# Moving the routing, the second mixture's units and the drains among the attention tiles of the final round

## The diff under test

The same steps are done, on the same data, by the same engines; their positions in slots b = 1 to 7 of the final round differ. The first ff chunk starts at position 9 and not 18, the second at 31 and not 39. The even chunk's fe steps stood at 42, 44, ... 56, 59 and 60; they stand at 32, 34, 37, 39, 42, 44, 49, 51, 54 and 55. The odd chunk's (of the batch before) stay at 1, 3, ... 15, 18 and 19. The drains stand at 2, 21, 40 and 56, before at 2, 18, 34 and 51. At a position that ff and the even chunk's fe share, ff's step now comes first.

```diff
+FE_APART = {32: "unit0", 34: "unit1", 37: "unit2", 39: "unit3", 42: "unit4", 44: "unit5", 49: "unit6", 51: "unit7", 54: "turn", 55: "out"}
...
-DRAINS_AT = {"plain": (2, 18, 34, 50), "late": (2, 27, 34, 50), "p4": (2, 30, 34, 61), "ff": (2, 18, 34, 51)}
+DRAINS_AT = {"plain": (2, 18, 34, 50), "late": (2, 27, 34, 50), "p4": (2, 30, 34, 61), "ff": (2, 21, 40, 56)}
...
-    def put_fe(into, base, c):
-        for off, step in FE_STEPS.items():
+    def put_fe(into, base, c, steps=FE_STEPS):
+        for off, step in steps.items():
             into.setdefault(base + off, []).append(("fe", c, step))
...
             drains[r, b] = DRAINS_AT["ff"]
             if b > 1:
                 put_fe(here, 1, 2 * b - 3)
-            put_fe(here, 42, 2 * b - 2)
             for h in range(2):
-                put(here, 18 + 21 * h, "ff", 2 * (b - 1) + h, FF_STEPS)
+                put(here, 9 + 22 * h, "ff", 2 * (b - 1) + h, FF_STEPS)
+
+            put_fe(here, 0, 2 * b - 2, FE_APART)
```

## What the kernel has to compute

```python
    t = t + _L3_attn_ref(_ln_t(t), ...)          # its final pass: softmax(q k) v, then out @ Wo + bo
    t = t + _L3_ffn_ref(_ln_t(t), ...)

def _L3_ffn_ref(x, Ins_tk, gate_w, expert_w, expert_b, gamma_w, beta_w, rmod_w):
...
    logits = xf @ gate_w + router_gamma
    probs = jax.nn.softmax(logits.astype(jnp.float32), axis=-1)
    rw, sel = jax.lax.top_k(probs, TOP_K)
    combine = jnp.sum(jax.nn.one_hot(sel, E, dtype=rw.dtype) * rw[..., None], axis=1)
...
    eo = jnp.einsum('nl,eld->end', xf, expert_w) + expert_b[:, None, :]
    mod = gam[:, None, None] * eo + bet[:, None, :]
    out = jnp.einsum('ne,end->nd', combine, mod)
```

## Baseline

| | |
|---|---|
| time, median of 3 runs | 4429.55 us (4428.67 to 4433.61) |
| profiled execution | 4429.56 us, span 4427.9 us, mean granted TensorE clock 0.991 |
| PE busy over the span | 4204.8 us, 95% |
| ACT busy | 3227.3 us, 73% |
| DVE busy | 2062.4 us, 47% |
| PE busy, 3500 to 3600 us (update rounds) | 99.77 us of 100 |
| PE busy, 3900 to 4000 us (final round) | 94.33 us of 100 |
| PE, ACT and DVE busy, 4300 to 4427 us (last slot's end and tail) | 93.13, 31.16, 79.42 us of 127 |

### One profiled run, no edit

One profiled execution on the slowest core, in us unless ns is written; L12 is line 12 of the kernel. 1 busy time (PEld: TensorE's weight loads), 2 busy tenths in 40 slices (PEclk: granted clock), 3 DMA queues, 4 the chain that ended last, 5 costly groups with the idle time before them and its releaser, 6 DMA issues.

```text
span 4427.9 us, 173242 instructions
## 1 busy us (share of the span) xinstructions
PE 4204.8 (95%) x78953; PEld 2382.7 (54%) x79000; DVE 2062.4 (47%) x4501; ACT 3227.3 (73%) x3613; POOL 414.7 (9%) x689
## 2 busy tenths in 40 slices
PE   6999999999999999999999999999999999999996
PEld 3555555555554444444555566666666665555552
DVE  5555444555446566564444454222222224455446
ACT  3878778777884333323888899999999997666761
POOL 1111111000000000000111111011011000000000
PEclk8999999999999999999999999999999999999998
DMA  5433333222232322322433344333333332222210
GB/s 143 121 120 110 104 91 115 79 72 70 77 80 42 68 60 70 69 64 51 126 111 100 106 122 120 94 98 96 99 97 98 94 104 70 63 63 64 66 54 13
DMA packets 173362, 383.27 MB, mean 87 GB/s; under 512 B 35384, under 2 KB 37450, under 8 KB 172044
## 3 DMA queue, kind: packets, MB, share of 16 engines
q1 hardware_dynamic: 133180, 256.72, 20.5%
q0 software_dynamic: 39440, 115.39, 10.0%
HBM read 251.65 MB, written 95.16 MB: 78 GB/s over the span
## 4 chain that ended last, share of the span: by engine, by line
PE 60%; ACT 27%; DVE 9%; issue 3%; DMA 0%; SPq 0%; POOL 0%; ACTq 0%; DVEq 0%
ACT ring L1030 26%; PE scores L872 17%; PE acc L889 14%; PE side L679 12%; PE scores L679 10%; PE acc L679 5%; DVE weights L1424 2%; PE acc L894 1%; DVE kc L1114 1%; DVE tmp L1116 0%; DVE kc L1113 0%; DVE gsm L1130 0%; ACT tmp L990 0%; ACT tmp L989 0%; DVE tq L1443 0%
## 5 line engine op out<-in xcount | busy, mean ns | idle before, releaser
L1030 ACT ACTIVATE ring<-scores 128x1024 f32<-128x1024 f32 x3072 | 2889.1, 1032 | 612.8 <-PE scores L872 607.6
L872 PE MATMUL scores<-ops 96*32 96x256 bf16 (+1 forms) x49152 | 1906.8, 275 | 77.3 <-ACT ring L1030 58.7
L889 PE MATMUL acc<-ring,vop 128*32 128x256 f32 x24576 | 1871.2, 380 | 1.7 <-issue 1.4
L872 PEld LDWEIGHTS scores<-ops 96*32 96x32 bf16 (+1 forms) x49152 | 1080.6, 96 | 1189.0 <-ACT ring L1030 940.2
L889 PEld LDWEIGHTS acc<-ring,vop 128*32 128x32 f32 x24576 | 715.0, 111 | 14.5 <-issue 2.1
L1443 DVE STREAM_TRANSPOSE tq<-acc 128x512 f32<-128x512 f32 x192 | 137.3, 715 | 902.6 <-PE acc L889 832.8
L1054 ACT ACTIVATE ring<-scores,spare 128x512 f32<-128x512 f32 x256 | 175.0, 687 | 493.3 <-PE scores L679 493.1
L679 PE MATMUL scores<-att,weights 128*128 128x512 f32 x1024 | 462.3, 594 | 6.7 <-DVE ring L1527 5.8
L679 PEld LDWEIGHTS scores<-att,weights 128*128 128x128 f32 x1024 | 192.4, 190 | 249.2 <-issue 239.5
L1527 DVE SCALAR_TENSOR_TENSOR ring<-scores,spare,ring 128x512 f32<-128x512 f32 x256 | 190.0, 749 | 283.0 <-ACT ring L1054 282.7
L594 POOL DMA_DIRECT2D att<-anorm x320 | 158.8, 502 | 1204.1 <-DVE anorm L1452 1200.8
(11 more groups left out here) (294 smaller groups left out, 2412.0 us busy)
## 6 DMA issues: line engine op xcount, KB each, us to landing
ops<-qp_scratch SPq DMA_DIRECT2D x672, 128.0 KB
ops<-kp_scratch SPq DMA_DIRECT2D x480, 128.0 KB
qp_scratch<-q_parts POOLq DMA_DIRECT2D x95, 384.0 KB, 3.9
ops<-gate_scratch SPq DMA_DIRECT2D x128, 256.0 KB
vop<-val_scratch SPq DMA_DIRECT2D x48, 512.0 KB, 3.4
vop<-ktok_scratch SPq DMA_DIRECT2D x48, 512.0 KB, 4.2
val_scratch<-vst POOLq DMA_DIRECT2D x94, 256.0 KB, 4.5
att<-anorm POOLq DMA_DIRECT2D x320, 64.0 KB, 2.7
```

Source lines behind the costliest of these rows:

```text
L872: ins = pe.matmul(into[c:c + 32, j * QW:(j + 1) * QW], k_op[g][0:K, j, kt * 128 + c:kt * 128 + c + 32], q_op[g][0:K, j, qq * QW:(qq + 1) * ...
L889: ins = pe.matmul(acc[hf][32 * j:32 * j + 2 * D, lo:lo + QW], v_op[g][:, kt, j, :], ring[:, w % RINGS, j * QW:(j + 1) * QW], start=(kt == ...
L1030: act.activation(vtile[:] if item is None else ring[:, w % RINGS, :], scores[n % 2][:], ACT.Exp, scale=ROUND_SCALE[r]).then_inc(probs_read ...
```

## Measured

Run time went down by 0.59%.

The changed kernel takes 4404.92 us (median of 6 runs, 4403.2 to 4406.82), against 4430.27 us before (6 runs); the ratio is 0.9941, with a 95% interval of 0.9931 to 0.9951. The forecast was 4406 us. The profiled execution took 4406.73 us, its span is 4405.0 us, 22.9 us shorter than before.

What follows compares the result with a forecast made beforehand. TensorE was taken to set the pace of the final round's seven last attention slots; waits falling from about 4.6 to 1.3 us a slot, 3.3 us in each of seven, 23 us in all, gave 4406 us, range 4396 to 4419.

Steps and rivals of the forecast that it cites:

- The two large waits: TensorE's waits before even-chunk units, behind the third drain and the choice of gates: 1.09 and 2.31 us a slot would go.
- Half of the waits for ScalarE: In the seven last slots, about half of TensorE's 6.9 us of waits for ScalarE would go.
- The wait behind the drain at position 2: In a slot, TensorE's 0.47 us wait behind the drain at position 2 would stay.
- The sizes on either side: TensorE's waits in each of the seven last slots: about 4.6 us before the change, about 1.3 us after.
- The way it could have gone wrong: First routing's projection, position 9: heads landing 5 us late in every slot would give about 4441 us; slower had 0.02.

## Looking back

### Why the prediction was right

**The main cause.** The change moves work and removes none; it is 25.3 us faster (4430.27 to 4404.92 us, ratio 0.9941) because TensorE, which sets the pace of the last seven attention slots, waits half as long there. Its waits in the seven slots sum to 39.1 us before and 19.5 after, and 17.3 us of the difference are waits for VectorE (30.8 to 13.5 us). From the same step just ahead of these slots to the last wait in them the two profiled executions take 683.8 and 660.6 us: 23.2 us less, of which 19.6 are waits. The other 3.6 us are TensorE's own busy time (644.1 to 640.5 us). About 1.6 us of them is a stretch in which its clock had fallen after such a wait, once in these slots before and not after the change; the other 2 us are 0.3 us a slot (89.66 to 89.34), which no run isolates.

**The two large waits go: right.** The prediction put most of the gain on the 1.09 and 2.31 us of a slot that stood where a drain (2.2 us of VectorE) and the choice of gates (about 4 us) lay among units of the second mixture two tiles apart. Both are gone. With the units spaced out and the new order (at a position that both share, the routing's step ahead of the unit's), but routings and drains as before, the kernel took 4419.81 us, 10 to 12 us less than before (ratio 0.9977); with the new order and no spacing it took 4430.11 us (ratio 0.9999). With a slot's last drain moved from position 51 to 61 as well it took 4415.9 us (ratio 0.9969), which the noise does not tell from 0.9977. With everything but the spacing it took 4412.31 us, 7.4 us more than the change, and one wait of 2.20 us a slot was back. So the spacing is worth 7 to 10 us. That drain moved by itself, to position 61 or 57, gained nothing (4427.76 us, ratio 0.9996, and 4428.91 us, ratio 0.9993).

**Half of the waits for ScalarE go: right.** The wait for ScalarE in the first routing fell from 1.10 to 0.51 us in six of the seven slots, and all waits for ScalarE from 8.3 to 4.6 us. The prediction's reason was that the square-root steps now fall among units. The first slot agrees with it: it has no units there, and its wait is still 1.09 us.

**The wait behind the drain at position 2 stays: right,** at 0.54 us in most slots, for the 0.47 us that the prediction took from one.

**The sizes on either side: both too small.** The prediction had a slot of about 93 us with 4.6 us of waits before and 1.3 after. A slot was 95.3 us long, and the waits were 5.6 (39.1 / 7) and 2.8 (19.5 / 7). The first came of a window that ended ahead of the last slot's two large waits, and of a row of 1.4 us that was left out. The second: the transpose of the gates and the bias behind it wait 0.93 and 0.55 us, not 0.3 each, since five tiles after a unit are not quite enough for that unit and the choice of gates; and the first of the seven slots waits 1.38 us for the heads. The errors cancel in part: 3.3 us a slot were predicted, the waits gave 2.8, and busy time, on which the prediction did not count, gave another 0.5. That the forecast of 4406 us came within 1.1 us of the measured time is in that part luck.

**The way it could have gone wrong: harmless in six of seven slots.** The first routing, nine tiles sooner, could have had to wait for the heads of the slot before. Where units of the mixture stand ahead of it, it does not: in the second slot the last send ends at 3780.3 us and the projection runs at 3786.3 with no wait. In the first slot, which has no such units, TensorE is there 2.8 us after the last send and waits 1.38 us. The prediction reckoned with a landing of 2.7 us, the median; in the first slot the four took 2.4 to 4.5 us, with a median of 2.6.

**What the prediction did not see.** It took the sooner start for mere room, and did not use that a routing step now comes ahead of a unit's at a shared position. With the sooner start and that order, but units and drain to one another as before, the kernel took 4418.64 us, 11.5 us less than before. With the sooner start and the old order it took 4431.98 us against 4431.49, with the order alone 4430.11: neither gains by itself. In the traces both shorten waits, by 4.4 and 5.6 us in all. But in those kernels one wait of 2.3 us a slot is left, and TensorE's clock fell seven and five times, nearly always behind it, at about 1.57 us each, against once before; that took the gain back. With both together the clock still fell five times, but the waits were 10.5 us shorter than before and the busy time some 4 us (apart from the falls). The change leaves two waits of 1.38 and 1.09 us in its first slot and none over 0.93 in the others, and in its profiled execution the clock did not fall in these seven slots.

### What to carry to other kernels

When the pacing engine hands pieces in turn to another one and waits for each, count what that other engine has in its queue between two pieces: a long block (4 us here) wants the next piece that much later, and a second block (a 2.2 us drain) should not stand beside it. Where a short step and a long one share a place, put first the one whose input is there already; here that shortened the waits by 5.6 us, but the time only together with other parts of the change. And before calling a removed wait worthless, look at the granted clock behind the waits that are left: with a slot's last drain moved from position 51 to 61, 8.9 us of waits were gone, the lower clock cost 8.5 us more, and the time did not change beyond the noise (ratio 0.9996, 0.9986 to 1.0006).

### What the runs showed of the hardware

TensorE's granted clock fell from 1.00 to 0.50 (2.4 to 1.2 GHz) for about 3 us after waits of 2.1 to 2.3 us that followed busy stretches. Now and then it fell after the 1.1 us wait for ScalarE too, as once in the kernel with spaced units, the new order, and routings and drains as before (wait up to 4279.15 us, then the stretches):

```profile
4275.00:4280.00 5.00, 3.91 (x104) 2.28 (x96) 0.69 (x1) 4.96 (x7) 0.00 (x0) 1.00 0.55 195
4280.00:4282.00 2.00, 2.00 (x36) 1.71 (x36) 0.57 (x3) 1.07 (x3) 0.00 (x0) 0.94 0.14 45
4282.00:4284.00 2.00, 2.00 (x36) 1.18 (x28) 0.00 (x0) 1.46 (x2) 0.00 (x0) 0.50 0.00 0
```

It was not a matter of the wait's length alone: 2.31 us stood in all seven slots of the kernel before and the clock fell once; 2.13 us stood in all seven with a slot's last drain moved from position 51 to 57 and it fell each time; with it at 61, in six; and with the change's sooner routings and its drains, but units every two tiles, 2.20 us stood in all seven and it fell once. What decides between them was not isolated. The Trainium skill, "TensorE: Matmul & The Clock Gate", Part 1 on the clock gate, says that the clock is gated by how busy TensorE has lately been and has just these two levels; the rows agree, with 1.00 ahead of the wait and 0.50 behind it.
